# Cross-attention keys of two batches in five rounded passes, with a new order of steps

**Profile.** How to read it: one execution, slowest core, us unless ns; L and a number is a source line. 1 busy time by engine, 2 the same in 40 slices (tenths; PEclk the granted TensorE clock), 3 DMA queues, 4 the chain that set the end, 5 groups by cost and what they waited for, 6 DMA issues and landing times.

```text
span 852.3 us, 24298 instructions
## 1 busy us (share of the span) xinstructions
PE 813.0 (95%) x9269; PEld 687.6 (81%) x9269; DVE 611.6 (72%) x1151; ACT 364.5 (43%) x588; POOL 213.5 (25%) x236
## 2 busy tenths in 40 slices
PE   6669999999999999999999999999999999999995
PEld 5458788887978788897878888887888879786874
DVE  2357686877868687786868777786868778686663
ACT  4334526344453625344362534445263444525240
POOL 2321230313223131322313032322303132221223
PEclk9789999999999999999999999999999999999998
DMA  5670403213040412304040320404031130400000
GB/s 169 210 233 15 145 16 108 66 35 126 25 145 25 123 35 74 97 13 145 25 145 12 98 73 19 140 25 145 12 120 50 40 118 25 134 26 12 2 14 12
DMA packets 64364, 65.16 MB, mean 76 GB/s; under 512 B 6982, under 2 KB 60390, under 8 KB 63974
## 3 DMA queue, kind: packets, MB, share of 16 engines
q1 hardware_dynamic: 64332, 64.71, 25.0%
HBM read 43.44 MB, written 20.97 MB: 76 GB/s over the span
## 4 chain that ended last, share of the span: by engine, by line
PE 84%; DVE 6%; ACT 2%; issue 2%; POOL 2%; SPq 1%; DMA 1%; DVEq 0%; POOLq 0%
PE ps_B L446 25%; PE ps_B L682 10%; PE ps_A L446 8%; PE ps_B L477 7%; PE ps_B L662 6%; PE ps_A L559 4%; PE ps_A L539 4%; PE ps_A L568 4%; PE ps_B L617 3%; PE ps_A L511 3%; PE ps_B L647 2%; PE ps_B L667 2%; PE ps_A L572 2%; ACT p_old L823 2%; POOL rs L1146 1%
## 5 line engine op out<-in xcount | busy, mean ns | idle before, releaser
L1176 POOL TENSOR_TENSOR cq_lo<-x,cq_hi 128x512 fp32r<-128x512 f32 x32 | 41.3, 1290 | 347.6 <-ACT cq_hi L866 347.6
L955 DVE TENSOR_REDUCE nmax<-ps_A 128x4 f32<-128x1024 f32 (+1 forms) x96 | 114.2, 1219 | 14.1 <-PE ps_A L511 12.9
L849 ACT COPY cv<-ps_B 120x512 f32<-120x512 f32 x32 | 18.8, 586 | 139.5 <-PE ps_B L617 139.5
L877 ACT ACTIVATE p_x<-ps_B 120x1024 f32<-120x1024 f32 x64 | 64.4, 1025 | 24.1 <-PE ps_B L667 23.7
L446 PE MATMUL ps_B<-x_hi,w_xq_hi 128*128 128x256 f32 x256 | 74.5, 291 | 0.1
L446 PE MATMUL ps_B<-w_xo_hi,cq_hi 128*128 128x256 f32 x256 | 73.6, 287 | 0.0
L1029 DVE TENSOR_REDUCE nmax_x<-ps_B 128x8 f32<-128x960 f32 x64 | 71.1, 1151 | 2.9 <-PE ps_B L647 2.7
L446 PE MATMUL ps_B<-w_xo_lo,cq_hi 128*128 128x256 f32 x256 | 71.9, 281 | 0.0
L446 PE MATMUL ps_B<-w_xo_hi,cq_lo 128*128 128x256 f32 x256 | 71.8, 281 | 0.0
L446 PE MATMUL ps_B<-x_hi,w_xq_lo 128*128 128x256 f32 x256 | 71.5, 279 | 0.0
L446 PE MATMUL ps_B<-x_lo,w_xq_hi 128*128 128x256 f32 x256 | 71.4, 279 | 0.0
(11 more groups left out here) (151 smaller groups left out, 2217.4 us busy)
## 6 DMA issues: line engine op xcount, KB each, us to landing
q_st<-scr_q SPq DMA_DIRECT2D x64, 128.0 KB, 2.4
k_st<-scr_k SPq DMA_DIRECT2D x64, 128.0 KB, 2.5
x_T<-in_xT SPq DMA_DIRECT2D x16, 256.0 KB, 3.2
scr_q<-q_hi SPq DMA_DIRECT2D x16, 256.0 KB, 3.3
scr_q<-q_lo SPq DMA_DIRECT2D x16, 256.0 KB, 3.5
scr_k<-k_hi SPq DMA_DIRECT2D x16, 256.0 KB, 3.6
scr_k<-k_lo SPq DMA_DIRECT2D x16, 256.0 KB, 3.8
q_st<-scr_q SPq DMA_DIRECT2D x64, 64.0 KB, 2.5
```

The costliest lines, as they stand in the source:

```text
L877: nc.scalar.activation(p_x[0:NK, n % 2].rearrange("p j c -> p (j c)"), S[0:NK].rearrange("p k c -> p (k c)"), ACT.Exp, scale=DX ** -0.5).t ...
L955: nc.vector.tensor_reduce(dst, src, AX.X, ALU.max, negate=True).then_inc(s, 1)
```

**Starting point.**

| | before |
|---|---|
| median of 3 runs | 854.62 us |
| profiled execution, own time | 854.37 us |
| its span in the profile | 852.3 us |
| PE busy | 813.0 us, 95% |
| weight loads (PEld) busy | 687.6 us, 81% |
| DVE busy | 611.6 us, 72% |
| ACT busy | 364.5 us, 43% |
| POOL busy | 213.5 us, 25% |
| PE's share of the chain that ended last | 84% |
| mean granted TensorE clock | 0.983 |

**Reference program.**

```python
def _L0_xattn_ref(x, context, Wq, Wk, Wv, Wo, bo):
    q = (x @ Wq).reshape(B, Nq, h, dh)
    k = (context @ Wk).reshape(B, Nk, h, dh)      # context 120 x 192, Wk 192 x 1024
    v = (context @ Wv).reshape(B, Nk, h, dh)
    scores = jnp.einsum('bqhd,bkhd->bhqk', q, k) * scale
    attn = jax.nn.softmax(scores, axis=-1)
    out = jnp.einsum('bhqk,bkhd->bqhd', attn, v).reshape(B, Nq, h * dh)
    return out @ Wo + bo

x = _layernorm(x + _L0_attn_ref(x, ...), axis=-1)
x = _layernorm(x + _L0_xattn_ref(x, ctx_768, ...), axis=-1)
x = _layernorm(x + _L0_ffn_ref(x, ...), axis=-1)
```

**Change tried.** The keys of two batches are made together, in a new stage K that runs in even iterations only, in two steps of four blocks each. Context and Wk are laid out as for the values: 128 rows of high parts, 128 rows of low parts, and the remaining 64 rows with high and low part of the weight one above the other. A block is then five float32r matmuls of 240 columns (120 of each batch). Wk is split into its parts once, at the start, by ScalarE, VectorE and GpSimd in turn, from a staging buffer that Wv used before it; its load waits for the splitting of Wv. The context is loaded, rounded and subtracted once for two batches. The lists of steps of all engines are new, and the loop runs over pairs of iterations.

```diff
-PE_ORDER = ("S.wo A.n0 R.wo B.cv0 C.x2t A.v A.n1 C.ff B.x1t A.n2 A.n3 B.ck A.n4 A.n5 B.cq0 A.mt B.cq1 B.n0 A.s0 "
-            "A.s1 B.n1 A.s2 B.n2 B.n3 X.qk B.mt B.cv1 A.o0 B.s0 B.s1 A.s3 B.o0 B.o1 A.s4 B.s2 A.s5 B.s3 B.o2 A.o1 "
-            "B.o3").split()
...
-DVE_ORDER = ("S.wo A.n0 S.xn R.wo C.x2t R.xn A.n1 C.ff A.n2 A.n3 C.res B.x1t B.ck A.n4 A.n5 C.nrm B.cq0 B.cq1 B.n0 "
-             "B.n1 B.n2 B.n3 X.qk A.o0 B.o0 B.o1 B.o2 B.o3 A.o1").split()
...
+PE_ORDER = ("S.wo K.ck0 R.wo B.cv0 A.n0 K.ck1 C.x2t A.n1 A.n2 B.x1t C.ff A.n3 B.cq0 A.n4 A.n5 B.cq1 A.mt A.v B.n0 "
+            "B.n1 A.s0 B.n2 A.s1 B.n3 A.s2 B.cv1 B.mt A.o0 B.s0 B.s1 A.s3 B.o0 B.o1 X.qk A.s4 B.s2 B.s3 A.s5 B.o2 "
+            "B.o3 A.o1").split()
...
+DVE_ORDER = ("S.wo K.ck0 R.wo S.xn A.n0 R.xn K.ck1 C.x2t A.n1 B.x1t C.ff A.n2 A.n3 C.res A.n4 A.n5 C.nrm B.cq0 "
+             "B.cq1 B.n0 B.n1 B.n2 B.n3 A.o0 B.o0 B.o1 X.qk B.o2 B.o3 A.o1").split()
...
             load_x(1, True)
+            sp.wait_ge(alibi_set, 2)
+            sp.wait_ge(ones_row, 32)
             load_weight(3)
+            sp.wait_ge(w_split, 3)
+            sp.dma_start(xv_raw, xwv.rearrange("p k n -> p (k n)")).then_inc(ld_xv, 16)
...
+            sp.wait_ge(xv_split, 3)
+            sp.dma_start(xk_raw, xwk.rearrange("p k n -> p (k n)")).then_inc(ld_xk, 16)
...
-                if fill == "ck":
-                    for m in range(MX):
-                        mm = product_f32(S[:, m // 4, (m % 4) * NK:(m % 4 + 1) * NK],
-                                         lambda k: w_xk[:, k, m * P:(m + 1) * P], lambda k: c_T[:, k, :], range(KC))
-                        if m == MX // 2 - 1:
-                            mm.then_inc(sems["pe_b"], 1)
...
+            def k_(fill, n, again):
+
+                S = slot("K", fill)
+                slot_free("K", fill, n)
+                wait(pe, "pool_k", n, "c_lo")
+                if not again:
+                    pe.wait_ge(xk_split, 3)
+                c = [t[:].rearrange("p k j c -> p k (j c)") for t in (c_hi, c_lo)]
+                for i in range(4):
+                    m = 4 * int(fill[2]) + i
+                    cols = slice(m * P, (m + 1) * P)
+                    w_hi, w_lo, w_both = w_xk[0][:, 0, cols], w_xk[1][:, cols], w_xk[0][:, 1, cols]
+                    for j, (w, part) in enumerate(((w_hi, c[0][:, 0]), (w_hi, c[1][:, 0]), (w_lo, c[0][:, 0]),
+                                                   (w_both, c[0][:, 1]), (w_both, c[1][:, 1]))):
+                        mm = nc.tensor.matmul(S[:, i // 2, (i % 2) * 2 * NK:(i % 2 + 1) * 2 * NK], w, part, start=j == 0, stop=j == 4)
+                    if i % 2:
+                        mm.then_inc(sems["pe_k"], 1)
```

More of the change, by code:

```diff
@@ L35 @@
 KC = 2
-PC = DC // KC
 SLOT = 32
@@ L44 @@
 R_ALL = R_MAX + 1
-PE_ORDER = ("S.wo A.n0 R.wo B.cv0 C.x2t A.v A.n1 C.ff B.x1t A.n2 A.n3 B.ck A.n4 A.n5 B.cq0 A.mt B.cq1 B.n0 A.s0 "
-            "A.s1 B.n1 A.s2 B.n2 B.n3 X.qk B.mt B.cv1 A.o0 B.s0 B.s1 A.s3 B.o0 B.o1 A.s4 B.s2 A.s5 B.s3 B.o2 A.o1 "
-            "B.o3").split()
-ACT_ORDER = ("B.cs B.cv0 C.x2t A.v B.x1t X.x C.ff B.ck A.mt B.cq0 B.cq1 A.s0 A.s1 A.s2 X.qk B.cv1 B.mt B.s0 B.s1 "
-             "A.s3 B.h0 A.s4 B.s2 B.h1 A.s5 B.s3 B.h2 B.h3").split()
-DVE_ORDER = ("S.wo A.n0 S.xn R.wo C.x2t R.xn A.n1 C.ff A.n2 A.n3 C.res B.x1t B.ck A.n4 A.n5 C.nrm B.cq0 B.cq1 B.n0 "
-             "B.n1 B.n2 B.n3 X.qk A.o0 B.o0 B.o1 B.o2 B.o3 A.o1").split()
@@ new lines @@
+ACT_ORDER = ("K.cs K.ck0 B.cv0 K.ck1 C.x2t B.x1t C.ff B.cq0 A.mt B.cq1 A.v A.s0 A.s1 A.s2 B.mt B.cv1 X.x B.s0 B.s1 "
+             "B.h0 A.s3 X.qk B.h1 B.s2 B.s3 A.s4 A.s5 B.h2 B.h3").split()
+DVE_ORDER = ("S.wo K.ck0 R.wo S.xn A.n0 R.xn K.ck1 C.x2t A.n1 B.x1t C.ff A.n2 A.n3 C.res A.n4 A.n5 C.nrm B.cq0 "
+             "B.cq1 B.n0 B.n1 B.n2 B.n3 A.o0 B.o0 B.o1 X.qk B.o2 B.o3 A.o1").split()
+POOL_ORDER = ("K.cs S.wo R.wo C.res C.var X.x B.h0 B.h1 B.h2 R.xn B.h3").split()
+LAST_PE = ("S.wo R.wo B.x1t C.x2t B.cv0 B.cq0 C.ff B.n0 B.cq1 B.n1 B.n2 B.n3 B.cv1 B.mt B.s0 B.s1 B.o0 B.o1 B.s2 "
+           "B.s3 B.o2 B.o3").split()
@@ new lines @@
+LAST_ACT = ("B.x1t C.x2t B.cv0 B.cq0 C.ff B.cq1 B.cv1 B.mt B.s0 B.s1 B.h0 B.s2 B.h1 B.s3 B.h2 B.h3").split()
+LAST_DVE = ("S.wo R.wo S.xn R.xn B.x1t C.x2t B.cq0 C.ff B.n0 C.res B.cq1 B.n1 B.n2 B.n3 C.nrm B.o0 B.o1 B.o2 B.o3").split()
+LAST_POOL = ("S.wo R.wo C.res C.var B.h0 B.h1 B.h2 B.h3 R.xn").split()
+OFFSET = {"X": 2, "A": 1, "R": 0, "B": 0, "S": -1, "C": -1, "K": 0}
+BY_BANK = ("ck0", "ck1", "cq0", "cq1", "qk")
+SLOTS_OF = {"A": "AXR", "B": "BSCK"}
+WITHOUT_KEYS = [s for s in PE_ORDER if s[0] != "K"]
@@ L68 @@
+FILLS = [{k: [s for s in order if s[0] in v] for k, v in SLOTS_OF.items()} for order in (PE_ORDER, WITHOUT_KEYS, LAST_PE)]
+FIRST_SLOT = {k: [0, len(FILLS[0][k]) % 2, len(FILLS[0][k]) % 2] for k in SLOTS_OF}
 KEEP_BUSY = {("X.qk", 0): 34, ("B.n2", 15): 4, ("B.n3", 15): 2, ("B.cv1", 15): 2, ("B.s0", 15): 4, ("B.s3", 15): 3,
@@ L72 @@
 LAST_READER = {"X.qk": "dve_x k_lo", "A.v": "act_a v", "A.mt": "act_a mt", "R.wo": "dve_r add", "S.wo": "dve_s add",
-               "B.ck": "dve_b k_lo1", "B.x1t": "dve_b x_lo", "B.mt": "act_b mt", "C.x2t": "dve_c y_lo",
+               "K.ck0": "dve_k k_lo1", "K.ck1": "dve_k k_lo3", "B.x1t": "dve_b x_lo", "B.mt": "act_b mt", "C.x2t": "dve_c y_lo",
                "C.ff": "dve_c bias"}
@@ L104, in cross_steps @@
                                 **{f"h{n}": f"o_hi{n}" for n in range(4)}}),
-        "dve_b": steps_of(dve, "B", {"ck": "k_lo0 k_lo1", "x1t": "x_lo", "cq0": "q_lo0_bank0 q_lo0", "cq1": "q_lo1_bank0 q_lo1",
+        "dve_b": steps_of(dve, "B", {"x1t": "x_lo", "cq0": "q_lo0_bank0 q_lo0", "cq1": "q_lo1_bank0 q_lo1",
                                 **{f"n{n}": f"m{n}" for n in range(4)},
                                 **{f"o{n}": f"turn{n} rec{n} den{n} out{n}" for n in range(4)}}),
-        "pool_b": steps_of(pool, "B", {"cs": "c_lo", **{f"h{n}": f"o_lo{n}" for n in range(4)}}),
+        "pool_b": steps_of(pool, "B", {**{f"h{n}": f"o_lo{n}" for n in range(4)}}),
     }
@@ L122 @@
     **cross_steps(PE_ORDER, ACT_ORDER, DVE_ORDER, POOL_ORDER),
+    "act_k": steps_of(ACT_ORDER, "K", {"cs": "c_hi", "ck0": "k_hi0 k_hi1", "ck1": "k_hi2 k_hi3"}),
+    "dve_k": "k_lo0 k_lo1 k_lo2 k_lo3".split(),
+    "pool_k": ["c_lo"],
     "dve_s": "add stat0 stat1 aggr0 aggr1 norm0 norm1".split(),
@@ L131, with build_layer @@
 LAST_STEPS = cross_steps(LAST_PE, LAST_ACT, LAST_DVE, LAST_POOL)
-def build_layer(nc, xT, x, cT, cF, wqT, wkT, wvT, woS, xwq, xwk, xwv, xwo, bo, fwT, fa1, fa2, fb,
+def build_layer(nc, xT, x, cF, wqT, wkT, wvT, woS, xwq, xwk, xwv, xwo, bo, fwT, fa1, fa2, fb,
                 ident_in, mask_in, alibi_in, out):
@@ L146, in build_layer, with kind @@
         ps = {st: [ctx.enter_context(nc.psum_tensor(f"ps_{st}{i}", [P, 2, 512], F32)) for i in range(2)] for st in "AB"}
-        last_iteration = [False]
+        now = [0, 0, 0]
+        def kind(i, odd):
+            return 2 if isinstance(i, int) and i == NB - 1 else odd
         def slot(st, fill):
@@ L153, in slot @@
             pool = "A" if st in SLOTS_OF["A"] else "B"
-            return ps[pool][FILLS[last_iteration[0]][pool].index(f"{st}.{fill}") % 2]
+            which = kind(now[0], now[2])
+            return ps[pool][(FIRST_SLOT[pool][which] + FILLS[which][pool].index(f"{st}.{fill}")) % 2]
         def pair(name, shape):
@@ L161, in build_layer @@
         w_xq = pair("w_xq", [P, KD, H * DX])
-        w_xk = sb("w_xk", [PC, KC, H * DX])
+        w_xk = [sb("w_xk_hi", [P, KC, H * DX], F32R), sb("w_xk_lo", [P, H * DX], F32R)]
         w_xv = [sb("w_xv_hi", [P, KC, H * DX], F32R), sb("w_xv_lo", [P, H * DX], F32R)]
@@ L203, in build_layer @@
         half = sb("half", [P, NT])
[L205 to L210, removed]
+        c_f = sb("c_f", [P, KC, 2, NK])
+        c_hi = sb("c_hi", [P, KC, 2, NK], F32R)
+        c_lo = sb("c_lo", [P, KC, 2, NK], F32R)
+        ck = pair("ck", [P, MX, 2, NK])
         cv = sb("cv", [NK, H * DX])
@@ L233, in build_layer @@
         mask_f, ident_f = r1[:].rearrange("p t d -> p (t d)"), o_s[:].rearrange("p n c -> p (n c)")[:, 0:P + 2 + P // 2]
-        alibi_stage = w_xk[:].rearrange("p k n -> p (k n)")
-        xv_raw = stage[0]
+        alibi_stage = stage[1]
+        xv_raw = xk_raw = stage[0]
         ffn_stage = [p_new[:, 0:4].rearrange("p (k a) c -> p k (a c)", k=KD),
@@ L245, in build_layer @@
         ld_xv, xv_split = sem("ld_xv"), sem("xv_split")
+        ld_xk, xk_split = sem("ld_xk"), sem("xk_split")
         ld_w = [sem(f"ld_w{n}") for n in range(5)]
@@ L280, in wait_apart @@
                 eng.wait_ge(q, v)
-        PLAIN = [(woS, w_o), (xwk, w_xk)]
+        PLAIN = [(woS, w_o)]
         WEIGHTS = [(wqT, w_q, stage[0][:, 0:512]), (wkT, w_k, stage[0][:, 512:1024]), (wvT, w_v, stage[0][:, 1024:1536]),
@@ L294, in run_iterations, with iteration @@
         def run_iterations(eng, order, last, before={}, **stages):
[L297 to L300, removed]
```

(165 more changed lines are left out.)

6 lines of the change are left out of this document (3 added, 3 removed).

**Predicted.** The prediction took TensorE to bound the kernel, busy 48.62 of 49.00 us in a steady iteration. Its sum was 854.6 - 22.7 (keys) + 6 (odd-iteration stalls) + 3 (start) = 841 us, range 829 to 864 us.

**After the run.** Slower: a run takes 4.5% more time than it did.

The changed kernel takes 895.21 us (median of 4 runs, 884.59 to 896.35), the kernel before 854.95 us in the same comparison: 1.0447 times as long, 95% interval 1.0406 to 1.0488. It is 40 us slower. The mean granted clock was 0.965 in the run of 884.59 us and 0.949 to 0.955 in the others.

The account below looks back on a forecast made before the run.

Parts of the forecast that it names:

- what TensorE no longer does should come off the time: Steady iteration: TensorE busy 48.62 of 49.00 us, VectorE with slack, so cheaper keys remove 22.7 us over eight pairs.
- the losses at the start: At the start: keys wait for Wv's split, then a load and three more splitting steps; 3 us charged.
- The price of the new keys: Keys on TensorE: 40 passes of 240 columns at 117 ns, 4.68 us for two batches instead of 7.52 us.
- the load of the weights: In each TensorE pass: the 128-column weight load sets a floor of 117 ns.
- The way to slower that it named: Keys' passes: float32r under 256 columns runs at float32 rate, some 210 ns each; about 870 us; slower by over 0.5%: 0.18.
- The pairs of 120-column matmuls: Sixteen 120-column matmuls, in pairs on half the rows: 1.17 us, about 120 ns per pair, no faster than 256 columns.
- The stall in odd iterations: Between output projection and transposes: VectorE's addition (0.70 us) delays transposes some 1 to 2 us; 6 us over eight iterations.

**Why the prediction was wrong.**

The forecast was 841 us, 14 us faster, within 829 to 864 us; the kernel takes 895 us. The main cause of the slowdown is TensorE's loop, which now holds two iterations. Its pass went from 1216 to 2380 records of the trace, its code no longer stays loaded (56 blocks of 16 KB are loaded between 215 and 735 us, where there were none), and each of the five jumps back takes some 3.9 us instead of 0.2 us, with 3.4 us at half the clock behind it. With TensorE's iterations written out in place of the loop, and nothing else changed, the kernel took 871.3 us, 24 us less; with a pass of two iterations in the kernel before, and nothing else changed, it took 877.6 us, 23 us more. With the kernel before written out it took 857.5 us, 0.3% more, while 49 blocks were loaded in the same stretch, so it is the jump in the long pass that costs and not loading in sequence. That each jump waits for its target to be loaded again is inferred from these runs: the trace shows one load of 0.88 us within a jump of 4.0 us, and what fills the rest stays open.

The step of the prediction that failed is its first: it took "what TensorE no longer does should come off the time" from one steady iteration of 49 us, and its sum had no term for the loop at all. The jump is invisible in that iteration, as it cost 0.2 us. Two terms that it did have were also far too small, the losses at the start and those of the steady part: even with the jumps gone, 871.3 us lies above the range and above the kernel before.

The Trainium skill, "Runtime: NRT & Kernel Launch", section "Instruction fetch mechanics", states an instruction memory of 128 KiB or 2048 instructions for TensorE, filled in blocks of 16 KiB or 256 instructions, and that a taken branch to a target outside the current window of two pages must fetch it before execution goes on. The traces agree with the first figure and with the stall: a pass of 1216 records looped without one block loaded, a pass of 2380 had 56 blocks loaded between 215 and 735 us and stood still at each jump. They do not agree with a window of two pages for TensorE, as the loop of 1216 records is longer than four blocks of 256; here the measurement decides.

Point by point:

- The price of the new keys was right. The prediction took 117 ns a pass for 240 columns as well, 4.68 us for two batches; the 40 passes took 2.24 and 2.44 us. That the load of the weights sets this time, as it said, was not tried. The way to slower that it named, 210 ns for a pass of under 256 columns, did not happen. The pairs of 120-column matmuls that it read as 120 ns apart start 111 to 159 ns apart, 129 ns in the mean.
- The stall in odd iterations, where VectorE adds the self-attention output before it normalises the cross-attention output, was foreseen at 1 to 2 us each, and 6 us in all were charged. TensorE waited there some 0.7 us in each of seven odd iterations, 5.0 us; an eighth such wait stands in the last iteration, where it was before the change too. This term was right in place and about right in size.
- Other losses of the steady part were missed. From the first output projection of cross-attention (the step that opens an iteration) to the last, the keys save 23.6 us (15 old groups of 3.76 us against 7 pairs of 4.68 us), yet with the jumps gone this part took 728.3 us against 726.5 us before, so 25.4 us are lost in it. A pair of iterations at full clock takes 96.7 us where the keys alone would make it 95.1 us; beside the stall above, TensorE waits some 0.3 us in each of 15 iterations for the shift row's transfer, and as long for VectorE's low part of the queries. Over seven pairs that is some 11 us. And the clock is halved for 27.3 us of this part, against 3.4 us before, which costs about half of the 24 us between them, 12 us; both figures are estimates. Which of the waits makes the clock fall was not tried.
- The start was charged 3 us and costs 16.8 us. With the jumps gone, the old order and the new keys, the first output projection of cross-attention starts at 108.9 us, 5.0 us later than before; with the new order it starts at 120.3 us. So 11.5 us come with the new order, and 5 us with what else the change brings there, the keys' weights and the keys. In the changed kernel TensorE waits 4.6 us at once for the keys' weights to be split; with the old order it has no such wait at the start. Before that first projection the clock is halved for 44 us instead of 20 us. Which step's place does it was only argued from the chain of waits: the next batch's self-attention projections, now late in the order, start at 58.5 us and take 4.98 us, mostly at half clock, where before the change they filled a gap from 43.9 us on and took 3.09 us.

In sum, of the 42 us between the two spans, 23.5 are the jumps and 16.8 the start, and the steady part without the jumps adds 1.8 us, the difference of 25.4 us lost and 23.6 us saved.

**What to carry to other kernels.**

Before an unroll of a hardware loop, count the instructions of one pass on the busiest engine. Here a pass of 1216 records stayed loaded and passes of 2380 and 2428 did not, and each jump back then stopped the engine for 2.4 to 3.5 us; where between 1216 and 2380 the limit lies was not measured. The sign in a profile is more packets in the instruction queue together with idle time right behind the loop's branch. The releaser that the waits name there may be a bystander, so look at the branch's own duration. And an order tuned for the steady iteration is also the order of the start, where little overlaps yet: here the clock was halved for 44 of the first 121 us, and the new order's 11.5 us at the start took back much of what the cheaper keys save.

**What the runs showed of the hardware.**

- TensorE's taken jump takes 0.21 us with a pass of 1216 records and 3.5 to 4.6 us with one of 2380 or 2428. Code in sequence is loaded with 0.07 us more in an iteration of 49 us in the trace, and with 0.3% more (0.03 to 0.6%) over the runs.
- Behind the idle stretches of 3.1 to 3.4 us at the jumps of the changed kernel the clock was halved for 3.4 us each time, and the matmuls of 256 columns in S.wo then started 213 ns apart instead of 120 ns, so that S.wo took 7.51 us instead of 5.94 us.
- A float32r pass of 240 columns costs 112 to 122 ns, as much as one of 256 columns and as a float32 pass of 120 (117 ns both). The Trainium skill, "TensorE: Matmul & The Clock Gate", Part 1, has two states of this clock in its table, 1.2 and 2.4 GHz, and puts a third only where three cores of a die run dense matmuls. The traces agree for this one core: the granted clock is 0.5 or 1.00 in every record, and a figure between is the mean over a stretch that holds both.
